# A graph network layer: features finished two row blocks behind, VectorE's loop in pairs, and the first pieces gathered ahead of the row pairs

### What does this kernel compute?

```python
def _L0_gnn_ref(x, A, theta, W, b, k):          # k = 4
    S = _laplacian(A)                            # A / sqrt(row sum i) / sqrt(row sum j)
    S = _poly(S, theta)                          # I + t0 S + t1 S S
    S = _laplacian(S)
    rank = jnp.argsort(jnp.argsort(-S, axis=-1), axis=-1)
    mask = jnp.where(rank < k, jnp.float32(1.0), jnp.float32(0.0))
    S = S * mask
    x = S @ x
    return x @ W.T + b
...
x = _layernorm(x + _L0_gnn_ref(x, adj, L0_gnn_theta, L0_gnn_W, L0_gnn_b, 4), axis=-1)
x = _layernorm(x + _L1_gnn_ref(L1_gnn_t, x, adj), axis=-1)
x = _layernorm(x + _L2_gnn_ref(x, adj, L2_gnn_W, L2_gnn_b), axis=-1)
x = _layernorm(x + _L3_gnn_ref(x, adj, L3_gnn_weight), axis=-1)
```

### Which lines change?

- VectorE: `finish` of a block runs two blocks later, ahead of the scaling of the row and behind the first two splits, where it ran one block later, behind `select`. Picks (`best`, `best_idx`) have two buffers and are gathered from directly; `hand_over` with its two copies is gone. The loop's body holds two units.
- ScalarE: the square root for `finish` moves into the middle of the unit's splits.
- GpSimd: a block's feature rows are gathered once its picks are there and `gathered` has been read by the finish before. The first unit's four pieces are gathered as soon as the lists are there, ahead of the waits for the stores; its four slots follow behind those waits. The wait for `own_stored` moves to ScalarE.
- TensorE: the second layer's products run three blocks behind (`LAG` 3, was 2).

```diff
-    LAG = 2
+    LAG = 3
...
-        best = sb("best", [P, 8], F32)
-        next_best = sb("next_best", [P, 8], F32)
-        next_idx = sb("next_idx", [P, 8], U32)
-        gather_idx = sb("gather_idx", [P, TOP], U32)
+        best = sb("best", [P, 2, 8], F32)
+        best_idx = sb("best_idx", [P, 2, 8], U32)
...
+            def gather_piece(v, b, idx):
+                if not (isinstance(v, int) and v == 0):
+                    wait_apart(pool, listed_ready, v * UNIT + (b + 1 - UNIT))
+                pool.indirect_dma_start(out=listed_f[0:SLOT, b, :], ...
...
+            def gather_rows(v, b, idx):
+                if not (isinstance(v, int) and v == 0):
+                    if b < UNIT - 1:
+                        wait_apart(pool, slot_used[b], v)
+                    else:
+                        wait_apart(pool, tile_ready, v * CH)
+                pool.indirect_dma_start(out=slots[0:SLOT, b].rearrange("p u n -> p (u n)"), ...
...
             def gather_unit(v, h):
                 wait_apart(pool, picked, v + 1)
                 for b in range(UNIT):
...
+                    gather_piece(v, b, picks[h])
+                    gather_rows(v, b, picks[h])
...
-            def gather_best(v, last=False):
-                if last:
-                    wait_apart(pool, row_used, v + 1)
-                else:
-                    wait_apart(pool, idx_ready, v + 1)
+            def gather_best(v, h, last=False):
+                wait_apart(pool, row_used, v + 1)
+                if not last:
+                    wait_apart(pool, gathered_used, v + 1)
...
             pool.wait_ge(lists_ready, 1)
+            pick(0, 0)
+            pool.wait_ge(picked, 1)
+            for b in range(UNIT):
+                gather_piece(0, b, picks[0])
             pool.wait_ge(slots_zeroed, 1)
             pool.wait_ge(xw_stored, 16)
             for u in range(DEPTH):
                 pool.wait_ge(r_stored[u], 16 * turns[u])
-            for h in range(2):
-                pool.wait_ge(own_stored[h], 16 * KB // 2)
             pool.wait_ge(tp_ready[3], KB)
-            pick(0, 0)
-            gather_unit(0, 0)
+            for b in range(UNIT):
+                gather_rows(0, b, picks[0])
...
-            def unit(v, after_first=True):
+            def unit(v):
                 for b in range(UNIT):
+                    if b == UNIT // 2 and not (isinstance(v, int) and v < 2):
+                        deviation0(v - 2)
                     split_listed(v + 1, b)
-                if after_first:
-                    deviation0(v - 1)
...
-            def unit(v, after_first=True):
+            def unit(v, h):
+                first = isinstance(v, int) and v == 0
                 for b in range(UNIT // 2):
                     split_listed(v + 1, b)
+                if not (isinstance(v, int) and v < 2):
+                    finish(v - 2, h)
+                if not first:
+                    dve.wait_ge(row_used, v)
                 scale_row(v)
                 for b in range(UNIT // 2, UNIT):
                     split_listed(v + 1, b)
                 step.settle_apart()
-                select(v)
-                if after_first:
-                    finish(v - 1)
-                hand_over(v)
+                select(v, h)
...
-            unit(0, after_first=False)
-            with dve.Fori(1, more * KB + (KB - 1)) as v:
-                step.enter(v - 1, 10)
-                unit(v)
-                step.leave(more * KB + (KB - 2))
+            unit(0, 0)
+            unit(1, 1)
+            unit(2, 0)
+            with dve.Fori(2, units * (KB // 2)) as pair:
+                step.enter(pair - 2, 16)
+                unit(pair * 2 - 1, 1)
+                unit(pair * 2, 0)
+                step.leave(units * (KB // 2) - 2)
 
+            finish(more * KB + (KB - 3), 1)
+            dve.wait_ge(row_used, total - 1)
```

### What does the profiler show before the change?

How to read it: one execution, slowest core, us unless ns; L and a number is a source line. 1 busy time by engine, 2 the same in 40 slices (tenths; PEclk the granted TensorE clock), 3 DMA queues, 4 the chain that set the end, 5 groups by cost and what they waited for, 6 DMA issues and landing times.

```text
span 519.1 us, 14079 instructions
## 1 busy us (share of the span) xinstructions
PE 418.1 (81%) x5494; PEld 288.8 (56%) x5494; DVE 346.2 (67%) x822; ACT 153.9 (30%) x259; POOL 284.4 (55%) x349
## 2 busy tenths in 40 slices
PE   0885777878787999899999999899879924896991
PEld 0774776878785544445454444444445413795991
DVE  1544888879866167767876766876757776446736
ACT  4695977677344210111111011110110000111113
POOL 1545776766470457777777767777766250321000
PEclk9999999999999999999999999999989965798896
DMA  7979999884570698989988897888878100000001
GB/s 272 257 246 305 343 322 308 284 300 185 181 280 9 254 348 316 322 306 371 356 292 300 311 370 283 343 317 307 302 280 324 61 18 5 7 3 3 4 4 40
DMA packets 34486, 118.60 MB, mean 228 GB/s; under 512 B 13008, under 2 KB 19280, under 8 KB 21456
## 3 DMA queue, kind: packets, MB, share of 16 engines
q1 hardware_dynamic: 21120, 56.04, 32.2%
q0 software_dynamic: 13312, 61.75, 32.0%
HBM read 110.56 MB, written 18.87 MB: 249 GB/s over the span
## 4 chain that ended last, share of the span: by engine, by line
PE 25%; DMA 22%; DVE 20%; issue 14%; POOL 8%; ACT 7%; SPq 2%; DVEq 1%; POOLq 0%; ACTq 0%
PE bank L1171 7%; DMA listed_f<-adjT,picks 6%; PE bank L1173 6%; PE bank L1172 6%; DMA slots<-adj 5%; DMA row<-adj 4%; POOL slots L507 4%; DVE slots L770 4%; DMA gathered<-xw,gather_idx 4%; ACT slots L597 3%; DVE next_best L977 2%; POOL gathered L521 2%; DMA r_pairs<-slots 2%; PE bank L1370 2%; DVE stats L952 1%
## 5 line engine op out<-in xcount | busy, mean ns | idle before, releaser
L1171 PE MATMUL bank<-slots,listed 128*128 128x512 f16 x256 | 97.0, 379 | 0.0
L1172 PE MATMUL bank<-slots,listed 128*128 128x512 f16 x256 | 97.0, 379 | 0.0
L1173 PE MATMUL bank<-slots,listed 128*128 128x512 f16 x256 | 97.0, 379 | 0.0
L1229 PE MATMUL bank<-ident,slots 128*128 128x128 f16 x512 | 60.0, 311 | 39.8 <-ACT slots L597 39.4
L507 POOL DMA_INDIRECT slots<-r_pairs,picks x64 | 64.4, 1006 | 41.2 <-PE bank L1173 22.4
L1229 PEld LDWEIGHTS bank<-ident,slots 128*128 128x128 f16 x512 | 52.1, 145 | 43.5 <-ACT slots L597 28.6
L498 POOL DMA_INDIRECT listed_f<-adjT,picks x64 | 62.4, 975 | 23.5 <-issue 15.5
L521 POOL DMA_INDIRECT gathered<-xw,gather_idx x60 | 57.3, 955 | 26.2 <-issue 14.7
L658 ACT ACTIVATE listed<-listed_f,t_scaled 128x128 f16<-128x128 f32 x64 | 25.0, 400 | 104.8 <-DMA listed_f<-adjT,picks 101.6
L922 DVE SCALAR_TENSOR_TENSOR listed<-listed_f,t_scaled,listed 128x128 f16<-128x128 f32 x64 | 21.3, 350 | 47.3 <-ACT listed L658 43.5
L1171 PE MATMUL bank<-slots,at 128*128 128x64 f16 x512 | 50.2, 198 | 3.2 <-DVE slots L1092 3.2
(11 more groups left out here) (201 smaller groups left out, 989.7 us busy)
## 6 DMA issues: line engine op xcount, KB each, us to landing
r_pairs<-slots SPq DMA_DIRECT2D x16, 1024.0 KB, 9.7
slots<-r_pairs SPq DMA_DIRECT2D x16, 1024.0 KB
slots<-adj SPq DMA_DIRECT2D x10, 1024.0 KB, 8.9
row<-adj SPq DMA_DIRECT2D x6, 1024.0 KB, 7.2
listed_f<-adjT SPq DMA_DIRECT2D x16, 64.0 KB, 9.4
own_pairs<-listed SPq DMA_DIRECT2D x16, 64.0 KB, 9.2
own_l<-own_pairs SPq DMA_DIRECT2D x16, 64.0 KB
listed_f<-adjT,picks POOLq DMA_INDIRECT x64, 3.7
```

The lines of the kernel that those rows point to most:

```text
L1171: nc.tensor.matmul(acc, lhs_hi, rhs_hi, start=start, stop=False, skip_group_check=skip)
L1172: nc.tensor.matmul(acc, lhs_hi, rhs_lo, start=False, stop=False, skip_group_check=skip)
L1173: return nc.tensor.matmul(acc, lhs_lo, rhs_hi, start=False, stop=stop, skip_group_check=skip)
L1229: ins = nc.tensor.transpose(banks[t][:, :].bitcast(F16)[:, bass.ts(k, P)], nat[u][:, part, bass.ts(h * KB // 2 + k, P)], ident16[:, :])
```

### How long did it take before?

| What | us |
|---|---|
| median of 3 runs (lowest to highest) | 520.87 (515.11 to 523.41) |
| profiled execution, its own time | 521.45 |
| its span | 519.1 |
| TensorE matmul busy in the span | 418.1 (81%) |
| VectorE busy | 346.2 (67%) |
| GpSimd busy | 284.4 (55%) |
| ScalarE busy | 153.9 (30%) |

### Faster or slower?

The edit cost 8.3% of the run time.

| What | before | after |
|---|---|---|
| median of 5 runs, us | 518.73 (515.11 to 523.41) | 566.09 (557.8 to 570.55) |
| ratio | | 1.0834, 95% interval 1.077 to 1.0899 |
| profiled execution, its own time / its span, us | 521.45 / 519.1 | 570.38 / 568.6 |
| TensorE matmul / VectorE / GpSimd / ScalarE busy, us | 418.1 / 346.2 / 284.4 / 153.9 | 443.5 / 343.0 / 286.1 / 152.7 |

The account below looks back on a forecast made before the run. GpSimd's gather issue, 15.3 us a block, was taken as the bound, exceeded by the new circle. Twelve intervals at about 16.8 instead of 15.7 cost 13 us, the last gives 2 back: 521 + 11 = 532 us, range 515 to 541.

Parts of the forecast that it names:

- What bounds the loop before: Loop over 16 row blocks: GpSimd's gather issue, 15.3 us a block, is the bound; pairing VectorE's loop wins at most 5 us.
- The first unit's pieces ahead: Before the loop: the first unit's pieces start some 5 us earlier, which was given nothing.
- The order makes a circle of 16.7 to 17.2 us: Row-block loop: finish between splits and scaling closes a circle of waits, 17.2 us, or 16.7 with sooner pieces, over GpSimd's 15.3.
- the two links that had been measured: Circle in the row-block loop: 13.4 us without the finish and 3.8 us for the finish, together 17.2 us.
- pieces land half a microsecond sooner in the loop: Piece gathers in the loop: landing half a microsecond sooner than the two at its start brings the circle to 16.7 us.
- The 13.4 us from the loop's start: Circle at the loop's start, without the finish: 188.90 - 175.53 = 13.4 us, where nothing else delayed it.
- The last interval gives some 2 us back: Last interval between row blocks: its finish is done before TensorE is, which gives some 2 us back.
- The sum, 521 + 11 = 532 us: Whole kernel: predicted 532 us, range 515 to 541; slower by over 2% was given 0.52.

### Why the prediction had the sign right and the size wrong

The main cause: VectorE's finish, 4.0 us, was put behind the split of a piece and ahead of the scaling. That made it a link of a closed circle of waits (a piece lands, its split, the finish, the scaling, TensorE's own block and slot 0, the gather into slot 0, the gather of the next piece), which grew past the 15.3 us in which GpSimd issues the twelve gathers of a block and which had set the pace, and behind the longer wait TensorE's clock fell to half, which lengthened the circle again. In the profiled executions blocks came 19.4 us apart instead of 15.7. With the finish moved ahead of the splits and all else of the change kept, the kernel took 520.04 us against 520.53 of the kernel before.

- **What bounds the loop before** (GpSimd's gathers, 15.3 us a block, so that pairing VectorE's loop can win 5 us at most): right. With the finish put ahead of the splits the blocks came 15.6 us apart, with pieces 0 and 1 gathered ahead of slot 0 15.7, and neither kernel came out faster than the one before. The 415.09 from which the forecast took its 15.7 us is the second of four scalings, and the first starts at 414.49; that changes nothing at 15.7.
- **The first unit's pieces ahead, worth nothing**: right as far as the runs show. The four gathers start at 136.9 instead of 142.2 us, but ScalarE splits these pieces as soon as it is done with its lists, at 154.9 instead of 155.8. All else of the change together, this part among it, gave a ratio of 0.9989.
- **The order makes a circle of 16.7 to 17.2 us, longer than GpSimd's 15.3**: the mechanism was right. The chain of waits of the changed kernel goes round this circle block after block, and with pieces 0 and 1 gathered ahead of slot 0, which cuts it while the finish stays where the change put it, the kernel took 525.11 us. The size was taken too low, the first of two terms that failed: the two links that had been measured gave 17.2, and the forecast went on with 16.8, on the hope that pieces land half a microsecond sooner in the loop than the 4.3 us at its start. No run shows that: in the chain of the changed kernel they landed after 4.3 to 4.9. With ten matmuls a block that nothing uses, which kept TensorE at work through its wait and its clock at 0.99, a block took 17.4 us in the median and 18.0 in the mean of the twelve intervals that carry the circle (211.71 to 427.81, over 12).
- **The 13.4 us from the loop's start, put into the sum as they were**: this is the second term that failed, and the larger one. In them TensorE's own block and slot 0 take 5.4 us at the full clock. In the 13 blocks of the changed kernel they took 6.7 to 8.3 us, 7.6 in the mean, because a longer circle means a longer wait for TensorE, and its clock fell behind that wait. In one block it waited 2.83 us, from the last product of the layer behind to the first own product at 290.73; some 1.5 us later its matmuls of 512 columns started 0.43 us apart instead of 0.22, the lower of its two levels of 1.2 and 2.4 GHz, and stayed there for about 3 us. Over the 13 blocks the granted clock fell from 0.99 to 0.86. The Trainium skill's page "TensorE: Matmul & The Clock Gate" (section "Wait — 56ns, not 53.3ns?") gives 426.7 and 215.7 ns between such matmuls at the two levels, and the trace agrees: 0.43 and 0.22 us. The same page of the Trainium skill, section "HAM oscillation — how this bites in real kernels", tells of a loop that falls to the low clock in every turn because of its waits; here the trace shows such a loop, in all 13 blocks, with the slow matmuls themselves on the path that the next turn waits for. Filling the wait with ten matmuls a block that nothing uses brought the clock to 0.99 and the time from 566.09 to 546.06 us.
- **The last interval gives some 2 us back**: right against the mean of 15.7 us by which the forecast counted, as it took 13.4 us (448.65 to 462.02). Against the 14.3 us that the same interval took before it gave back 0.9.
- **The sum, 521 + 11 = 532 us, range to 541**: the sign was right, the size a quarter. By the ratios the change costs 8.3%, 43 us of 520. With TensorE kept at work through its wait it costs 5.05%, 26 us: that is nearly all the circle, forecast at 11, and its 546.06 us alone lie above the range. The other 17 us are the clock, a term that the forecast did not have. They are the least that it costs, as one block of that run fell to half the clock too.

### What carries over to other kernels?

Before moving a piece of work earlier in one engine's program, follow the loop of waits that it joins, engine by engine, until it closes, and add up its links: the work is free only while that sum stays below the busiest engine's own time per turn. Work with no deadline belongs ahead of a wait, where it fills it, not between the wait and the operation that releases the others. And where TensorE is a link, a circle that makes it wait is to be priced a second time with its matmuls at half the clock.

### What was not expected of the hardware?

The half clock came behind waits of 2.67 to 5.39 us that stood between stretches of some 15 us in which TensorE worked without a gap. In 11 of the 13 blocks the first matmul behind the wait was slow already; in the other two the clock fell in the middle of the work that followed: at 290.73 five matmuls in a row started 0.22 us apart, then seven 0.43, then again 0.22.

The kernel before shows it too, once: behind its one wait of 3.48 us, for features, the matmuls fell to half the clock from 384.0 to 387.4 us, which is what the 0.99 of its 13 blocks stands for. From TensorE's timeline:

```profile
383.64 0.20 PE L1171 MATMUL bank<-x_mem,at 128*128 128x64 f16 x1 [3.48 <-DVE x_mem L1007]
...
386.31 0.63 PE L1172 MATMUL bank<-slots,own_l 128*128 128x512 f16 x1
386.74 0.63 PE L1173 MATMUL bank<-slots,own_l 128*128 128x512 f16 x1
```

There it came in one block, in the changed kernel in every block. The length of the wait alone does not tell when it comes: with the finish ahead of the splits it came behind waits of 2.16 and 2.19 us and not behind one of 2.15, and with pieces 0 and 1 ahead of slot 0 it did not come behind one of 2.91. What decides is not shown.

The clock of the first stage told nothing of the time. From 40 to 160 us it was granted 1.00 in the profiled execution before and 0.51 in that with the finish ahead of the splits, and both took about 520 us.
